# An attention block in one pass: VectorE's side work spread over more steps, later second scores, and thirteen constant products on TensorE

### What is the reference?

```python
h = concatenate([patches(x) @ W.T + b + pos, txt], axis=1)          # [8, 164, 256]
q, k, v = split(n @ Wq.T + bq), split(n @ Wk.T + bk), split(n @ Wv.T + bv)   # n = layernorm(h)
q_stp, k3, v3 = q @ Wqs.T + bqs, k @ Wks.T + bks, v @ Wvs.T + bvs   # three columns for each head
scores = (q @ k.T + q_stp @ cross(k3, v3).T) * temp
h = h + merge(softmax(scores) @ v) @ Wo.T + bo
n = layernorm(h)
gates = softmax(n @ Wg + bg); e = argmax(gates)
h = h + gates[e] * (silu(n @ W1[e] + b1[e]) @ W2[e] + b2[e])
```

### What does the change do?

- `LATE_LAG`: from the pairs of step 48 on the second scores come eight steps after the first ones and not six. Steps 48 and 49 form none, and the pipeline has 74 steps and not 72.
- The products of V (`v_rows`) are spread over `r` = 9 to 12, one half of a batch each, and not over 9 and 10.
- DVE's side work has other places: `row_stats` of the odd batch follows `add_out` at `r = 0`; the reciprocal of the sums and its spreading over partitions move to `r` = 1 and 2, and for the second batch to 8 (10 in duo 4) and 11; one copy of `row_stats` is dropped. ACT's `centre` and POOL's `weigh_sums` move with them.
- The gate's rows use bank 6 or bank 7 by batch (`gate_bank`).
- `keep_busy`: one product of the identity (128x128) with 256 constant columns, its result read by nobody, at 13 steps: `r` = 13, 15 of duo 1; 1, 2, 9, 10, 11, 12 of duo 4; 1, 2, 6, 7, 9 of duo 5.

```diff
-LAG = 6
+LAG, LATE_LAG = 6, 8
 PAIRS = B * H // 2
-STEPS = 72
+LIGHT = PAIRS - 16
+STEPS = PAIRS + LATE_LAG + 2
...
+        def gate_bank(ob):
+            return bank[6] if ob < 3 else bank[7] if ob < B - 2 else bank[1 - ob % 2]
+
+        def shifted_in(n):
+            if n < LIGHT:
+                return n - LAG
+            return n - LATE_LAG if n - LATE_LAG >= LIGHT - LAG else -1
+
+        def weighed_in(n):
+            return shifted_in(n - 1) if n % 2 == 0 and n else -1
...
+            def keep_busy(free):
+                mm(bank[free][:, 0:CONST_W], ident, cst[:, :], start=True, stop=True)
...
-                    elif r in (9, 10):
-                        v_rows(dd, r - 9)
+                    elif r in (9, 10, 11, 12):
+                        v_rows(dd, (r - 9) // 2, (r - 9) % 2)
...
                 if dd > DUOS:
-                    if r in (3, 4):
-                        out_part(even, 2 * r - 6)
-                        out_part(even, 2 * r - 5)
-                    elif r == 7:
+                    if r in (4, 5):
+                        out_part(even, 2 * r - 8)
+                        out_part(even, 2 * r - 7)
+                    elif r == 8:
                         turn_rows(even)
...
+                if dd == 1 and r in (13, 15):
+                    pe.wait_ge(v_ok, 3)
+                    keep_busy(5)
+                elif dd == DUOS and r in (1, 2, 9, 10, 11, 12):
+                    pe.wait_ge(h_ok, odd + 1)
+                    keep_busy(5)
+                elif dd > DUOS and r in (1, 2, 6, 7, 9):
+                    pe.wait_ge(h_ok, B - 3)
+                    keep_busy(6)
...
             for n in range(STEPS):
-                if 0 <= n - LAG < PAIRS:
-                    shifted_scores(n - LAG)
+                if 0 <= shifted_in(n) < PAIRS:
+                    shifted_scores(shifted_in(n))
                 if n % 4 == 0 and 4 <= n <= PAIRS:
                     turn_maxima(n // 4 - 1)
-                if n % 2 == 0 and 0 < n - LAG - 1 < PAIRS:
-                    weigh_values(n - LAG - 1)
+                if 0 < weighed_in(n) < PAIRS:
+                    weigh_values(weighed_in(n))
                 if n < PAIRS:
                     scores(n)
                 pieces(n // 16 + 1, n % 16)
...
@@ row_stats, VectorE
-                    last = v.bn_aggr(mv2[:, c, :], stats2[:, c, :])
+                    last = v.bn_aggr(mv[:, 2 * ob + c, :], stats2[:, c, :])
...
-                v.tensor_copy(mv[:, 2 * ob:2 * ob + 2, 0], mv2[:, :, 0])
...
@@ later_pieces, VectorE
-                if odd > 0:
-                    if r == 0:
-                        add_out(odd)
-                    elif r == 1:
-                        row_stats(odd)
+                if odd > 0 and r == 0:
+                    add_out(odd)
+                    row_stats(odd)
                 if dd > DUOS:
-                    if r == 0:
+                    if r == 2:
                         invert(even)
-                    elif r == 1:
+                    elif r == 3:
                         spread(even)
-                    elif r == 5:
+                    elif r == 6:
                         add_out(even)
                         row_stats(even)
                 elif even >= 0:
-                    if r == 0:
+                    if r == 1:
                         invert(even)
                     elif r == 2:
                         spread(even)
-                    elif r == 8:
-                        invert(after)
                     elif r == 9:
                         add_out(even)
                     elif r == 10:
+                        row_stats(even)
+                    if r == (8 if dd < DUOS else 10):
+                        invert(after)
+                    elif r == 11:
                         spread(after)
-                        row_stats(even)
```

More of the change, by code:

```diff
@@ L136, in program @@
         stats2 = sb("stats2", [C, 2, 6])
-        mv2 = sb("mv2", [C, 2, 2])
         nmean = sb("nmean", [C, 2, 1])
@@ L552, in k_group, with v_rows @@
                 mm(o, sel_r[:, g, :], prodl[:, :], start=False, stop=True).then_inc(k_ps, 1)
[L554 to L560, removed]
+            def v_rows(dd, i, c):
+                if c == 0:
+                    pe.wait_ge(kl_ok, 4 * dd + 3 + i)
+                t0 = T * i + C * c
+                last = passes(bank[5 + 2 * i][0:C, D * c:D * c + D], lambda d: xth[:, d, t0:t0 + C],
+                              lambda d: xtl[:, d, t0:t0 + C], lambda d: wvh[:, d, :], lambda d: wvl[:, d, :])
+                if c:
+                    last.then_inc(v_ps, 1)
             def out_group(g):
@@ L590, in out_part @@
                     last.then_inc(o_ps, 1)
-            def gate_bank(ob):
-                return bank[6] if ob < B - 2 else bank[1 - ob % 2]
             def turn_rows(ob):
@@ L599, in turn_rows @@
                     pe.wait_ge(cra_ok, DUOS)
-                elif ob == 3 or ob == 5:
+                elif 3 <= ob < B - 2:
+                    pe.wait_ge(v_ok, B)
                     pe.wait_ge(lg_ok, ob)
@@ L736, in _ @@
                     pe.wait_ge(h_ok, B - 2)
+                    pe.wait_ge(lg_ok, B - 2)
                     out_group(0)
@@ L888, in copy_rows @@
                 act.wait_ge(g_ps, ob + 1)
-                fn(hct[:, :, :], (bank[6] if ob < B - 2 else bank[1 - ob % 2])[:, 0:T2].rearrange("p (n t) -> p n t", t=C), ACT.Copy).then_inc(g_ok, 1)
+                fn(hct[:, :, :], gate_bank(ob)[:, 0:T2].rearrange("p (n t) -> p n t", t=C), ACT.Copy).then_inc(g_ok, 1)
             def exps(m):
@@ L913, in pieces @@
                         high_k(dd, r - 5)
-                    elif r in (9, 10):
-                        values(dd, r - 9)
+                    elif r in (10, 12):
+                        values(dd, r // 2 - 5)
                     elif r == 14 and dd + 1 < DUOS:
@@ L924, in later_pieces @@
             def later_pieces(dd, r):
-                if r == 2 and dd >= 3:
+                if r == 1 and dd >= 3:
                     centre(2 * dd - 5)
-                elif r == 6 and dd > DUOS:
+                elif r == 7 and dd > DUOS:
                     centre(2 * dd - 4)
@@ L946, in _ @@
                     pieces((n - 1) // 16 + 1, (n - 1) % 16)
[L947 to L950, removed]
+                if 0 <= shifted_in(n) < PAIRS:
+                    exps(shifted_in(n))
+                if 0 < weighed_in(n) < PAIRS - 8:
+                    keep_sums(weighed_in(n))
                 later_pieces(n // 16 + 1, n % 16)
@@ L1080, in row_stats @@
                     dve.wait_ge(hc_ok, ob)
-                v.tensor_scalar(nmean[:, :, 0], mv2[:, :, 0], -1.0, None, ALU.mult).then_inc(mv2_ok, 1)
-                v.tensor_copy(mv[:, 2 * ob:2 * ob + 2, 0], mv2[:, :, 0])
-                v.tensor_scalar(mv[:, 2 * ob:2 * ob + 2, 1], mv2[:, :, 1], EPS, None, ALU.add).then_inc(mv_ok, 1)
+                v.tensor_scalar(nmean[:, :, 0], mv[:, 2 * ob:2 * ob + 2, 0], -1.0, None, ALU.mult).then_inc(mv2_ok, 1)
+                v.tensor_scalar(mv[:, 2 * ob:2 * ob + 2, 1], mv[:, 2 * ob:2 * ob + 2, 1], EPS, None, ALU.add).then_inc(mv_ok, 1)
             def copy_gate(ob):
@@ L1087, in copy_gate @@
                 v.tensor_copy(lgraw[:, 2 * ob:2 * ob + 2, :],
-                              (bank[6] if ob < B - 2 else bank[1 - ob % 2])[0:C, 0:2 * E].rearrange("p (x e) -> p x e", x=2)).then_inc(lg_ok, 1)
+                              gate_bank(ob)[0:C, 0:2 * E].rearrange("p (x e) -> p x e", x=2)).then_inc(lg_ok, 1)
             def find_max(m):
@@ L1188, in _ @@
                     pieces((n - 1) // 16 + 1, (n - 1) % 16)
-                if n % 2 == 0 and n - LAG - 1 > PAIRS - 8:
-                    normalise_last((n - LAG - 1 - PAIRS + 8) // 2)
+                if weighed_in(n) > PAIRS - 8:
+                    normalise_last((weighed_in(n) - PAIRS + 8) // 2)
                 later_pieces(n // 16 + 1, n % 16)
@@ L1397, in _ @@
                     place_maxima(n // 4 - 1)
-                if n % 8 == 7 and 15 <= n and n // 8 - 1 < B - 1:
-                    add_sums(n // 8 - 1)
+                if weighed_in(n - 1) in range(7, PAIRS - 8, 8):
+                    add_sums(weighed_in(n - 1) // 8)
                 if r == 2 and dd < DUOS:
@@ L1402, in _ @@
                 if dd > DUOS:
-                    if r == 1:
+                    if r == 3:
                         weigh_sums(2 * dd - 4)
@@ L1406, in _ @@
                     weigh_sums(2 * dd - 4)
-                elif dd >= 2 and r == 11:
+                elif dd >= 2 and r == 12:
                     weigh_sums(2 * dd - 3)
```

### What does the profiler show before the change?

One profiled execution on the slowest core, in us unless ns is written; L12 is line 12 of the kernel. 1 busy time (PEld: TensorE's weight loads), 2 busy tenths in 40 slices (PEclk: granted clock), 3 DMA queues, 4 the chain that ended last, 5 costly groups with the idle time before them and its releaser, 6 DMA issues.

```text
span 441.7 us, 7803 instructions
## 1 busy us (share of the span) xinstructions
PE 351.8 (80%) x2682; PEld 284.1 (64%) x2683; DVE 176.6 (40%) x450; ACT 153.7 (35%) x344; POOL 106.0 (24%) x135
## 2 busy tenths in 40 slices
PE   0945916888998999897969785239999999999990
PEld 0734805666776677664535454229999999999980
DVE  0343403654647284736273544821313232323210
ACT  1043331553546364444133225004333333333320
POOL 3030281123323242242221110030223231313010
PEclk9985966995999699966585669558999999999996
DMA  8920291251054104578342203068363535462000
GB/s 219 303 72 2 56 144 30 56 134 43 2 110 99 41 18 120 137 198 251 104 138 70 64 1 125 4 234 290 121 232 129 217 130 222 139 218 110 12 2 0
DMA packets 34505, 50.73 MB, mean 115 GB/s; under 512 B 6279, under 2 KB 28214, under 8 KB 34350
## 3 DMA queue, kind: packets, MB, share of 16 engines
q1 hardware_dynamic: 29820, 45.27, 35.0%
q0 software_dynamic: 3328, 5.09, 4.6%
q10 hardware_dynamic: 1330, 0.02, 0.1%
HBM read 37.15 MB, written 3.72 MB: 93 GB/s over the span
## 4 chain that ended last, share of the span: by engine, by line
PE 67%; DVE 12%; DMA 8%; SPq 4%; issue 3%; ACT 3%; POOL 1%; DVEq 0%; POOLq 0%; ACTq 0%
PE bank L775 15%; PE bank L785 14%; PE bank L501 9%; PE bank L587 8%; PE bank L675 6%; PE bank L656 4%; PE bank L631 4%; DMA qb<-qh 3%; DMA Hs<-in_txt 3%; SPq L369 2%; DVE mx L1093 2%; PE bank L613 2%; DMA hrow<-rows_dram,ids 1%; DVE Rb L1116 1%; SPq L352 1%
## 5 line engine op out<-in xcount | busy, mean ns | idle before, releaser
L1093 DVE TENSOR_REDUCE mx<-bank 82x4 f32<-82x656 f32 x64 | 53.5, 835 | 79.3 <-PE bank L631 79.1
L775 PEld LDWEIGHTS bank<-xt,W1r 128*128 128x128 f32 x576 | 71.3, 196 | 2.7 <-DVE xt L1278 0.9
L977 ACT ACTIVATE ht<-bank,b1c 128x128 f32<-128x128 f32 x144 | 44.8, 363 | 81.0 <-PE bank L775 81.0
L775 PE MATMUL bank<-xt,W1r 128*128 128x128 f32 x576 | 71.6, 279 | 0.5 <-DVE xt L1278 0.5
L785 PE MATMUL bank<-W2s,ht 128*128 x288 | 67.9, 379 | 0.0
L896 ACT ACTIVATE pt<-bank 82x656 f32<-82x656 f32 x64 | 45.4, 709 | 51.3 <-PE bank L656 50.9
L785 PEld LDWEIGHTS bank<-W2s,ht 128*128 128x128 f32 x288 | 52.0, 190 | 5.6
L1423 POOL DMA_INDIRECT out<-Y,ids x18 | 18.3, 1016 | 101.6 <-DVE Y L1300 101.6
L587 PE MATMUL bank<-wo_s,AO 128*82 128x256 f32 x112 | 39.2, 494 | 2.4 <-DVE lgraw L1087 1.3
L631 PE MATMUL bank<-kb,qb 60*82 60x164 f32 x256 | 26.1, 288 | 14.8 <-DMA qb<-qh 11.0
L1295 DVE TENSOR_TENSOR y<-bank,b_s 128x256 f32<-128x256 f32 x18 | 7.6, 424 | 70.1 <-PE bank L785 70.1
(11 more groups left out here) (174 smaller groups left out, 475.5 us busy)
## 6 DMA issues: line engine op xcount, KB each, us to landing
W1r<-in_w SPq DMA_DIRECT2D x36, 512.0 KB, 4.5
W2s<-in_w SPq DMA_DIRECT2D x32, 256.0 KB, 3.5
qb<-qh SPq DMA_DIRECT2D x32, 102.5 KB
kb<-kh SPq DMA_DIRECT2D x24, 102.5 KB
qb<-ql SPq DMA_DIRECT2D x16, 102.5 KB
rows_dram<-Hs SPq DMA_DIRECT2D x8, 160.0 KB
kb<-kl SPq DMA_DIRECT2D x12, 102.5 KB
b_s<-in_b SPq DMA_DIRECT2D x1, 1024.0 KB, 5.2
```

The source lines that it names most:

```text
L775: last = mm(bank[k // 2][:, P * (k % 2):P * (k % 2) + P], W1r[:, c % RING, d, P * k:P * k + P], xt[:, d, :], start=(d == 0), stop=(d == DC ...
L977: fn(ht[:, k, :], bank[k // 2][:, P * (k % 2):P * (k % 2) + P], ACT.Silu, bias=b1c[:, k:k + 1]).then_inc(silu_ok, 1)
L1093: v.tensor_reduce(mx[:, m // 4 % 2, :, :, m % 4].rearrange("q c x -> q x c"), pair01[0:C, :, 0:T2].rearrange("p x (c t) -> p x c t", c=2), ...
```

### What were the times without the change?

| what | value |
|---|---|
| median of 3 runs | 446.31 us (443.07 to 452.72) |
| the profiled execution | 443.51 us, its span 441.7 us |
| mean granted clock of PE over the span | 0.846 |
| PE busy | 351.8 us (80%) |
| DVE busy | 176.6 us (40%) |
| ACT busy | 153.7 us (35%) |
| POOL busy | 106.0 us (24%) |
| chain that ended last | PE 67%, DVE 12%, DMA 8%, SPq 4%, issue 3%, ACT 3% |

### What happened to the run time?

Faster: a run takes 3.3% less time than it did.

The changed kernel takes 430.28 us (median of 4 runs, 429.12 to 433.17); the kernel before took 448.81 us beside it (443.07 to 452.72). The ratio is 0.9665, with a 95% interval of 0.9627 to 0.9704. The executions of the kernel before fall into two groups, 443 to 449 and 450 to 453 us over all its runs here; every ratio in this document compares the faster executions of both kernels, and the trace of before is one of them, so a ratio is not the quotient of the medians. The profiled execution took 429.12 us, its span is 427.3 us.

What follows compares the result with a forecast made beforehand. The prediction took PE at its lower clock as the bound: 12 us for the clock and 3 us for closed gaps, against 3 us for constant products, gave -12 us, so about 434 us, range 421 to 448 us.

Steps and rivals of the forecast that it cites:

- PE is the bound and its lower clock the loss: Where the change acts, PE bounds the kernel because it works at a granted clock of 0.50 to 0.52.
- Where the clock would be won back: In four stretches, full clock would save PE 24.6 us; half of that, 12 us, was taken.
- four stretches at the lower clock: Stretches of 9.0, 20.0, 17.0 and 9.4 us, with PE busy 49.3 us together at half clock.
- the waits named beside the late stretches: Last three stretches: said to follow the maxima's DMA (3.0 us in two places) and one 3.0 us wait for DVE's maximum.
- The gaps closed in the light stretch, 3 us: Gaps in PE's work at the waits for DMA and DVE: 3 us saved out of 6.0 us.
- The constant products, 3 us of cost: Thirteen products of about 0.5 us at full clock, 6.5 us, half falling into gaps: 3 us of cost.
- The strongest way to the other side: Clock falls anyway; eleven products at 1.0 us each in the light stretch: about 451 us; slower by over 2% given 0.10.

### Why was the prediction right in its size and wrong in its place?

**The main cause.** The gain comes from the projections' part of the attention, duos 1 to 3 (a duo is 16 steps of the pipeline; these are steps 0 to 47), and there mainly from TensorE's clock. Before, V's products ended at `r` = 10, and VectorE's spreading and row statistics stood in one step beside them; TensorE then had little work (busy 1.71, 1.93 and 1.91 us of the 4.0 us ahead of each fall), its clock fell to the lower level at the end of each duo, for 10.2, 10.3 and 6.9 us, and it was busy nearly all of that time with work that takes half as long at the upper level: 26.87 / 2 = 13.4 us. The changed kernel has none of these falls and gains 13.95 us in these duos, from the maxima of pair 0 to those of pair 48; TensorE is busy 9.18 us less in them and idle 4.77 us less. That it is the spreading was shown by undoing it: with both parts undone and all the rest kept the kernel took 448.23 us (ratio 1.0016, interval 0.9958 to 1.0075). That it is the clock, and not the order of V's work, was shown by leaving V's products in two steps, which took 446.07 us, and filling the emptied steps with twelve products that nobody reads: 432.38 us. Over the three duos the fillers saved 12.2 us (131.53 to 119.34 us), though they themselves take time; the real work in their place saved another 2.4 us (116.93 us).

**That PE is the bound and its lower clock the loss: right.** The two kernels that kept the clock through the three duos took 430.28 and 432.38 us; of the three that lost it in all of them, the kernel before took 448.81 us, and the two with V's products put back took 446.07 and 448.23 us.

**Where the clock would be won back: the step that failed.** The prediction took four stretches at the lower clock, 49.3 us of busy time, three of them after step 48, and expected half of their 24.6 us back. Of duos 1 to 3 it counted one stretch of 9.0 us, at half its worth, 2.3 us; the three stretches there were worth 13.4 us. The three late ones, in the light stretch from step 48 on, where no projections are left, it put at about 10 us (40.3 us of busy time, halved for the clock and halved again). Cut at the changes of the clock, their length went from 47.8 to 34.2 us and PE's busy time in them from 39.65 (17.83 + 14.52 + 7.30) to 30.66 us (15.99 + 10.05 + 4.62), which is 4.5 us of work saved at most; from step 48 to step 63 the kernel is only 0.83 us faster. The two errors cancelled, and that the sum came near was luck: 434 us was forecast, 430.28 us measured. The prediction read the late stretch because its falls are the longest and most of the constant products are put there; it passed over short falls that come back in each duo. It also took the waits named beside the late stretches for what each of them follows. The clock fell at 202.9, 230.2 and 250.7 us. The 3.0 us wait for DVE's maximum lasted from 229.8 to 232.8 us, so 0.4 us of it had passed when the clock fell, and the two waits for the maxima's DMA ended at 203.8 and 251.3 us, after the falls beside them, and not ahead of them. In the 4.0 us ahead of 202.9 and 230.2 us TensorE was already pausing, busy 3.05 and 2.11 us.

**The gaps closed in the light stretch, 3 us: about right, and eaten up.** Between the maxima of pairs 48 and 63 PE stood idle 43.0 - 34.88 = 8.1 us before and 42.3 - 37.02 = 5.3 us after, 2.8 us less. But PE's busy time there rose by 2.1 us, with the constant products in it, so this part of the kernel is only 0.7 us shorter. The tail behind it is 2.6 us longer (197.2 to 199.8 us from the maximum of pair 63 to the end), and it is as long with both parts of the spreading undone and the rest kept.

**The constant products, 3 us of cost: as a sum near nothing.** Without all thirteen the kernel took 430.48 us (428.29 to 435.10), with them 430.28 us. Ten of them took 7.9 us of PE in the light stretch, more than the prediction's price, and they bought what they cost: from pair 48 to pair 63 it took 42.22 us with them and 42.27 us without. In duo 1, without its two, the profiled executions have a fall: 6.8 us with the spreading alone, and 10.2 us with only the thirteen products left out, which was the slowest of its four executions (435.10 us; the fastest took 428.29 us). With them there is none. What the two of duo 1 are worth was not run apart.

**The strongest way to the other side**, the clock falling all the same with the products on top, did not come in duos 1 to 3, but in duos 4 and 5 the clock did fall three times again, at 189.3, 216.6 and 237.1 us.

**What stays open.** The worth of the longer distance of the second scores: the spreading alone took 433.49 us, the same with the longer distance and duo 5's new places 430.48 us, and the intervals of the two ratios (0.9675 to 0.9856, 0.9552 to 0.9760) overlap. With the spreading undone, the longer distance, the constant products and the new places together brought nothing that can be measured (ratio 1.0016). And what exactly makes the clock fall: how busy TensorE was in the 4.0 us ahead of it does not decide alone (3.09 us and a fall in duo 3 with V's products back, 3.11 us and none in the changed kernel).

### What carries over to other kernels?

Look for every stretch at the lower clock, not for the longest alone: a fall that comes back in each round of a pipeline costs about half of the engine's busy time in it, each time. Put work that the kernel needs anyhow into the steps where the matrix engine would run thin, and keep the other engines' blocks out of those steps; here both were needed, and either alone gave about a third of the gain (442.45 us, with V's products spread) or none (446.07 us, with VectorE's work spread). Products that nobody reads can hold the clock nearly as well: twelve won 13.7 us in the duos with projections, where dense work follows them. In the light stretch, which is thin throughout, they cost what they gave.

### What did the runs show of the hardware that was not expected?

The clock fell without any long wait of TensorE: with V's products back, its longest wait between 135 and 141.5 us was 0.8 us, and in the 4.0 us ahead of the fall it was busy 2.91 us. With the same place filled to 3.37 or 4.00 us it stayed. Nearly the same busy time went with either outcome, though: with V's products back the clock fell in duo 3 after 4.0 us with 3.09 us busy, and in the changed kernel it stayed through 4.0 us with 3.11 us. The Trainium skill, "TensorE: Matmul & The Clock Gate", section "HAM oscillation — how this bites in real kernels", describes a kernel that loses its clock in every round because a wait for a transfer parts its bursts of products, and mends it by reordering the work. The trace agrees that the fall comes back in every round (at 100.5, 141.4 and 189.2 us) and that reordering mends it; here it took no long wait: in the kernel before, TensorE's longest waits in the 7 to 9 us ahead of the three falls were 1.5, 1.3 and 1.3 us.

A fall also outlasts the pauses ahead of it: with V's products back TensorE was busy 13.70 of the 13.70 us at the lower clock that followed. Two kernels that differ by less than a microsecond of idle time at that point (2.91 and 3.37 us busy of 4.0) parted there in their clock; with the falls in the other two duos they were some 16 us apart in the end, 446.07 and 430.28 us.
